# A linear attention tail behind four row scans: two key groups split into fp16 parts instead of one, and the order of the projections

## The edit

The key features of groups 3 and 2, not of 3 alone, are gathered in fp16 parts. GpSimd makes the high parts of both and the low parts of group 3; VectorE makes the low parts of group 2, behind the maxima of key group 1. The tokens of group 2 are written in parts too (a product with the 128 wide identity in place of the 64 wide one, and a copy of 256 columns in place of 128). The projections go keys 3, keys 2, queries 0, keys 0, queries 1, keys 1, queries 2, queries 3, where they went keys 3, keys 0, queries 0, keys 1, queries 1, keys 2, queries 2, queries 3; the gatherings go 0, 3 behind keys 1 and 1, 2 behind queries 2. The high parts of the queries stay at the same two places in ScalarE's order.

```diff
-PAIRED = 3
-GATHERED_AFTER = {(KEYS, 1): 0, (QUERIES, 1): PAIRED, (KEYS, 2): 1, (QUERIES, 2): 2}
+PAIRED = (3, 2)
+SINGLE = (0, 1)
+GATHERED_AFTER = {(KEYS, 1): (0, 3), (QUERIES, 2): (1, 2)}
 SLOTS = 6
-PROJECTIONS = ((KEYS, PAIRED), (KEYS, 0), (QUERIES, 0), (KEYS, 1), (QUERIES, 1), (KEYS, 2), (QUERIES, 2), (QUERIES, 3))
+PROJECTIONS = ((KEYS, 3), (KEYS, 2), (QUERIES, 0), (KEYS, 0), (QUERIES, 1), (KEYS, 1), (QUERIES, 2), (QUERIES, 3))
...
-            def parts_of_keys(d):
-
-                pool.wait_ge(elu_done, projection_of(KEYS, PAIRED, d) + 1)
-                nc.gpsimd.tensor_copy(kp_high[:, d, :], kp[:, 2 * PAIRED + d, :]).then_inc(k_high_ready, 1)
+            def high_of_keys(n, d):
+
+                pool.wait_ge(elu_done, projection_of(KEYS, PAIRED[n], d) + 1)
+                nc.gpsimd.tensor_copy(kp_high[:, n, d, :], kp[:, 2 * PAIRED[n] + d, :]).then_inc(k_high_ready, 1)
+
+            def low_of_first_keys(d):
+
                 pool.wait_ge(k_high_ready, d + 1)
-                nc.gpsimd.tensor_tensor(kp_low[:, d, :], kp[:, 2 * PAIRED + d, :], kp_high[:, d, :], ALU.subtract)\
+                nc.gpsimd.tensor_tensor(kp_low[:, 0, d, :], kp[:, 2 * PAIRED[0] + d, :], kp_high[:, 0, d, :], ALU.subtract)\
                     .then_inc(k_low_ready, 1)
...
             for d in range(2):
-                parts_of_keys(d)
+                high_of_keys(0, d)
+                low_of_first_keys(d)
+            for d in range(2):
+                high_of_keys(1, d)
             for u in range(UNITS):
                 low_of_queries(u)
...
-                by = ident_16 if NCH - 1 - n >= CH * PAIRED else halves_16
+                by = ident_16 if NCH - 1 - n >= CH * len(SINGLE) else halves_16
...
+            def gather_parts(m):
+
+                for d in range(2):
+                    if m == 0:
+                        pe.wait_ge(k_low_ready, d + 1)
+                    else:
+                        pe.wait_ge(k_low_by_dve, d + 1)
+                    for n in range(CH):
+                        high, low = (t[:, m, d, n * P:(n + 1) * P] for t in (kp_high, kp_low))
+                        token = tok_parts[:, CH * (PAIRED[m] - len(SINGLE)) + n, d]
+                        nc.tensor.matmul(gather_ps[:, 0:AUG], high, token[:, C:], start=False, stop=False, skip_group_check=True)
+                        loaded_product(gather_ps[:, 0:C], high, token[:, 0:C], False)
+                        last = nc.tensor.matmul(gather_ps[:, 0:AUG], low, token[:, C:], start=False,
+                                                stop=m == 1 and d == 1 and n == CH - 1, skip_group_check=True)
+                if m == 1:
                     last.then_inc(gather_done, 1)
...
+            def low_of_second_keys(d):
+
+                dve.wait_ge(k_high_ready, 2 + d + 1)
+                nc.vector.tensor_tensor(kp_low[:, 1, d, :], kp[:, 2 * PAIRED[1] + d, :], kp_high[:, 1, d, :], ALU.subtract)\
+                    .then_inc(k_low_by_dve, 1)
+
...
                 if (what, i) == (QUERIES, 0):
                     fold_with_norm()
+                if (what, i) == (KEYS, 1):
+                    for d in range(2):
+                        low_of_second_keys(d)
                 if (what, i) == (QUERIES, 2):
                     key_sums()
...
-                if (what, i) in ((KEYS, 1), (KEYS, 2)):
+                if (what, i) in ((KEYS, 0), (KEYS, 1)):
                     for d in range(2):
-                        high_of_queries(i - 1, d)
+                        high_of_queries(i, d)
```

More of the change, by code:

```diff
@@ L192, in build @@
         norm = sb("norm", [P, 4])
-        tok = sb("tok", [P, NCH, 2, AUG])
+        tok = sb("tok", [P, CH * len(SINGLE), 2, AUG])
         kp = sb("kp", [P, UNITS, CHUNK])
-        kp_high = sb("kp_high", [P, 2, CHUNK], F16)
-        kp_low = sb("kp_low", [P, 2, CHUNK], F16)
-        tok_parts = sb("tok_parts", [P, CH, 2, 2 * C + 1], F16)
+        kp_high = sb("kp_high", [P, len(PAIRED), 2, CHUNK], F16)
+        kp_low = sb("kp_low", [P, len(PAIRED), 2, CHUNK], F16)
+        tok_parts = sb("tok_parts", [P, CH * len(PAIRED), 2, 2 * C + 1], F16)
         qp = sb("qp", [P, UNITS, CHUNK])
@@ L272, in build @@
         q_high_by_pool = sem("q_high_by_pool")
-        k_high_ready, k_low_ready = sem("k_high_ready"), sem("k_low_ready")
+        k_high_ready, k_low_ready, k_low_by_dve = sem("k_high_ready"), sem("k_low_ready"), sem("k_low_by_dve")
         fold_row_done, fold_norm_ready = sem("fold_row_done"), sem("fold_norm_ready")
@@ L709, in wait_for_weights @@
             def wait_for_weights(what, i, w):
-                first = i == (PAIRED if what == KEYS else 0)
+                first = i == (PAIRED[0] if what == KEYS else 0)
                 if first and w is wqk_high:
@@ L755, in gather @@
                     for n in range(CH):
-                        last = nc.tensor.matmul(gather_ps[:, 0:AUG], kp[:, u, n * P:(n + 1) * P], tok[:, CH * i + n, d, :],
-                                                start=u == n == 0, stop=u == 2 * PAIRED - 1 and n == CH - 1,
+                        nc.tensor.matmul(gather_ps[:, 0:AUG], kp[:, u, n * P:(n + 1) * P], tok[:, CH * i + n, d, :],
+                                                start=u == n == 0, stop=False,
                                                 skip_group_check=True)
-                if i == PAIRED - 1:
-                    last.then_inc(gather_done, 1)
[L762 to L772, removed]
+            def gather_parts(m):
[12 more added lines that the diff above has]
+                if m == 1:
+                    last.then_inc(gather_done, 1)
             def turn_sums():
@@ L846, in _ @@
                     queries(i)
[L847 to L851, removed]
+                for group in GATHERED_AFTER.get((what, i), ()):
+                    if group in PAIRED:
+                        gather_parts(PAIRED.index(group))
+                    else:
+                        gather(group)
                 if (what, i) == (QUERIES, 0):
@@ L1186, in token_rows @@
                 m = NCH - 1 - n
-                to = tok_parts[:, m - CH * PAIRED, :, 0:2 * C] if m >= CH * PAIRED else tok[:, m, :, 0:C]
+                first = CH * len(SINGLE)
+                to = tok_parts[:, m - first, :, 0:2 * C] if m >= first else tok[:, m, :, 0:C]
                 act.activation(to, tok_ps[n % 2][:, 0:2 * to.shape[2]].rearrange("p (d c) -> p d c", d=2), ACT.Copy)\
```

## The computation

```python
def _L0_conv_ref(x, k_td, k_dt, k_lr, k_rl):     # four scans: down, up, left to right, right to left
    # each step: new = cur + relu(conv1d(prev, K)), width 9, 64 channels, 64 rows
    ...
def _L1_conv_ref(x, gn1_w, gn1_b, w_qkv, w_out, gn2_w, gn2_b):
    residual = x
    xn = group_norm(x, gn1_w, gn1_b)
    qkv = conv1x1(xn, w_qkv)
    q, k, v = jnp.split(qkv, 3, axis=1)
    q, k, v = (to_tokens(q), to_tokens(k), to_tokens(v))      # 4 heads of 32
    q = jax.nn.elu(q) + 1.0
    k = jax.nn.elu(k) + 1.0
    k_sum = k.sum(axis=2)
    kv = jnp.einsum('bhnd,bhne->bhde', k, v)
    qk_sum = jnp.einsum('bhnd,bhd->bhn', q, k_sum)
    qkv_out = jnp.einsum('bhnd,bhde->bhne', q, kv)
    out = qkv_out / (qk_sum[..., None] + EPS_ATTN)
    out = conv1x1(back_to_image(out), w_out)
    out = group_norm(out, gn2_w, gn2_b)
    return out + residual
```

## Where the time went without the edit

| | |
|---|---|
| median of 3 runs | 191.25 us (190.59 to 191.42) |
| the profiled execution, its own time | 190.85 us |
| its span, the slowest core | 189.0 us (cores: 188.4 to 189.0) |
| busy: PE (matmul) | 176.1 us, 93% |
| busy: DVE (VectorE) | 136.3 us, 72% |
| busy: ACT (ScalarE) | 107.6 us, 57% |
| busy: POOL (GpSimd) | 99.9 us, 53% |
| chain that ended last, by engine | PE 88%, DVE 4%, issue 2%, DMA 2%, POOL 1%, ACT 1% |
| granted TensorE clock, mean by core | 0.966 to 0.987 |

### One profiled run, no edit

How to read it: one execution, slowest core, us unless ns; L and a number is a source line. 1 busy time by engine, 2 the same in 40 slices (tenths; PEclk the granted TensorE clock), 3 DMA queues, 4 the chain that set the end, 5 groups by cost and what they waited for, 6 DMA issues and landing times.

```text
span 189.0 us, 10776 instructions; the slowest of 8 cores (188.4 to 189.0 us)
## 1 busy us (share of the span) xinstructions
PE 176.1 (93%) x4410; PEld 155.2 (82%) x4402; DVE 136.3 (72%) x835; ACT 107.6 (57%) x391; POOL 99.9 (53%) x346
## 2 busy tenths in 40 slices
PE   7989999999999999899999999999999999999910
PEld 2879999999898989799999998999999767965300
DVE  6656667677787877766767678778777679777871
ACT  4335675745777778534344443446454889875640
POOL 7436786948666744244444444444444319677252
PEclk9996999999999999969999999999999999999985
DMA  3333311300000000000000000030303100000007
GB/s 87 110 85 89 83 66 41 100 12 3 5 3 3 5 7 3 3 3 5 3 3 3 5 3 3 5 87 20 77 20 85 32 0 3 0 2 3 0 0 222
DMA packets 4641, 6.13 MB, mean 32 GB/s; under 512 B 944, under 2 KB 3376, under 8 KB 4592
## 3 DMA queue, kind: packets, MB, share of 16 engines
q1 hardware_dynamic: 4160, 4.86, 9.6%
q10 hardware_dynamic: 432, 0.59, 1.2%
HBM read 3.02 MB, written 1.05 MB: 22 GB/s over the span
## 4 chain that ended last, share of the span: by engine, by line
PE 88%; DVE 4%; issue 2%; DMA 2%; POOL 1%; ACT 1%; POOLq 0%; DVEq 0%
PE bank L579 22%; PE bank L608 16%; PE bank L618 13%; PE bank L595 13%; PE bank L575 9%; PE bank L756 3%; PE bank L837 2%; PE bank L727 2%; PE bank L745 2%; DMA image<-x 2%; PE bank L822 1%; PE bank L571 1%; PE bank L808 1%; PE bank L636 1%; PE bank L800 1%
## 5 line engine op out<-in xcount | busy, mean ns | idle before, releaser
L440 POOL TENSOR_TENSOR rest_ring<-image,high_ring 128x32 f32<-128x32 f32 x187 | 46.2, 247 | 48.0 <-DVE high_ring L893 45.6
L608 PE MATMUL bank<-down_ring,w_low 128*128 128x32 f16 x1260 | 69.6, 177 | 0.2 <-ACT down_ring L1160 0.2
L1160 ACT ACTIVATE down_ring<-high_ring 128x32 f16<-128x32 f16 x189 | 43.1, 228 | 45.5 <-DVE high_ring L893 40.7
L900 DVE SCALAR_TENSOR_TENSOR low_ring<-bank,rest_ring 128x32 f16<-128x32 f32 x187 | 35.9, 192 | 28.8 <-PE bank L618 22.0
L575 PE MATMUL bank<-warm 128*128 128x128 f16 x257 | 55.4, 219 | 0.0
L608 PEld LDWEIGHTS bank<-down_ring,w_low 128*128 128x128 f16 x1260 | 49.5, 96 | 0.4 <-DVE high_ring L893 0.3
L595 PE MATMUL bank<-high_ring,w_high 128*128 128x30 f16 x756 | 47.6, 177 | 0.0
L618 PE MATMUL bank<-low_ring,w_high 128*128 128x30 f16 x756 | 47.5, 177 | 0.0
L595 PEld LDWEIGHTS bank<-high_ring,w_high 128*128 128x128 f16 x756 | 32.5, 96 | 4.8 <-issue 1.4
L893 DVE SCALAR_TENSOR_TENSOR high_ring<-bank,image 128x32 f16<-128x32 f32 x187 | 34.8, 186 | 1.2 <-PE bank L595 0.9
L579 PE MATMUL bank<-high_ring,w_high 128*128 128x32 f16 x189 | 33.5, 177 | 1.9 <-issue 0.9
(11 more groups left out here) (154 smaller groups left out, 279.7 us busy)
## 6 DMA issues: line engine op xcount, KB each, us to landing
wts<-conv_w SPq DMA_DIRECT2D x3, 320.0 KB, 4.6
image<-x SPq DMA_DIRECT2D x2, 384.0 KB, 3.5
out<-rows SPq DMA_DIRECT2D x2, 256.0 KB, 3.1
out<-rows ACTq DMA_DIRECT2D x2, 256.0 KB, 3.3
low_high<-high_rows SPq DMA_DIRECT2D x6, 64.0 KB, 2.4
low_high<-low_rows SPq DMA_DIRECT2D x6, 64.0 KB, 2.5
high_ones<-high_rows SPq DMA_DIRECT2D x6, 64.0 KB, 2.0
rows_cst<-places SPq DMA_DIRECT2D x1, 256.0 KB, 3.7
```

The costliest lines, as they stand in the source:

```text
L440: nc.gpsimd.tensor_tensor(rest_ring[:, step_of(k, s) % RING, :], source_row(k, s), high_of(k, s), ALU.subtract)\
L608: nc.tensor.matmul(convolved(k, s)[:, to], w_low[:, k, d, :], down_of(*before_step(k, s))[:, of], start=False, stop=False, skip_group_chec ...
L900: nc.vector.scalar_tensor_tensor(out=low_of(k, s), in0=convolved(k, s), scalar=0.0, in1=rest_ring[:, step_of(k, s) % RING, :], op0=ALU.max ...
L1160: act.activation(down_of(k, s), high_of(k, s), ACT.Copy, scale=1.0 / LOW_SCALE).then_inc(down_ready, 1)
```

## A guess before measuring

TensorE was taken to set the pace, VectorE just behind. The split's 1.05 us saving would be lost to TensorE's idle 1.1 us and VectorE ending 0.8 to 1.9 us later: 192.8 us, range 191.4 to 193.5.

## Measured

The kernel needs nearly the same time, 0.48% more.

The changed kernel takes 192.07 us (median; 191.37 to 192.80), the kernel before 191.17 us beside it: a ratio of 1.0048, 95% interval 1.0037 to 1.0060, so 0.9 us slower. The profiled execution of the changed kernel took 191.38 us, with a span of 189.6 us on its slowest core.

A forecast was written before the change was run, and what follows sets the result against it.

The forecast's parts named there:

- TensorE waits about 1.1 us for the maxima of key group 0, behind the fold: Before the first gathering: TensorE wants these VectorE maxima near 159.7, but they end near 160.7 and 161.35; about 1.1 us idle.
- That alone leaves the key sums 0.3 to 0.4 us late: At the key sums: TensorE's idle time by itself makes them 0.3 to 0.4 us later than before, despite the split's saving.
- VectorE's differences collide with GpSimd's: Near 164 to 166: VectorE's two differences should wait for GpSimd's query differences of 1.14 us each, waiting 0.6 and 1.1 us.
- the fold was the sign of it: On VectorE: the 64x256 fold took 0.96 us, ending 0.14 us after GpSimd's difference, so it looked blocked until then.
- The collision makes the key sums up to 1.9 us late, and all that follows with them: VectorE's maxima of query group 2 end at 168.2, not 166.34: up to 1.9 us later, 0.8 after one wait.
- Without the collision 191.6 us, no measurable change: Strongest other side: VectorE ends near 166.5 and only 0.35 us is lost, 191.6 us; chance of same 0.35.
- Without the wait ahead of the gathering too, 190.2 us, 1.05 us faster: Before the first gathering: really faster would need TensorE's wait to vanish too, giving 190.2 us; chance of faster 0.05.

## Afterwards

### Why the prediction was right on the direction and the range, and where its sum was off

The prediction said 192.8 us, 1.6 us slower, with a range of 191.4 to 193.5. The kernel became 0.9 us slower, 192.07 us.

The main cause: in the new order TensorE stands waiting for results of VectorE, and VectorE, given two more instructions, is held up by GpSimd. From the first exponential of the keys to the first reciprocal the kernel takes 14.76 us where it took 13.94. The split did save 1.0 us of TensorE work (0.74 us for a group in parts, 1.73 to 1.79 in fp32), but two delays swallowed it and more. TensorE stood 0.98 us ahead of the first gathering, as the maxima of key group 0 now come behind the fold of the norms into the output weights; together with a wait of 0.3 us for accumulators that the new order also brings, it leaves the stretch 0.44 us longer than before, measured with GpSimd held back while VectorE made its differences. And the two differences collided with GpSimd's: 2.59 us for both where they take 1.29 alone, which made it 0.38 us more. With the fold put behind the maxima and GpSimd held back the stretch took 13.19 us and the kernel 190.33 us, 0.3% faster than the kernel before; with either one alone, 0.4% slower than the kernel before, no clear gain over the changed kernel's 0.48%.

Point by point:

- **TensorE waits about 1.1 us for the maxima of key group 0, behind the fold.** Right: 0.98 us. With the new order alone, and group 2 still in fp32, the same wait was 0.97 us and the kernel took 192.85 us beside 190.85 for the kernel before.
- **That alone leaves the key sums 0.3 to 0.4 us late.** Near, 0.44 us, but not by its working: an idle time of 1.1 less a saving of 1.05 leaves 0.05, and nothing stated makes up the rest. The runs show what does. The wait behind the fold costs 1.19 us and not only the 0.98 of idle time (with GpSimd held back, moving the fold took the stretch from 14.38 to 13.19 us). And TensorE waits 0.3 us more, for VectorE's maxima of query group 0, which free the accumulators of the last key projection; the prediction has no such wait. 1.19 and 0.30 less 1.05 is 0.44. That the number came close owes something to luck.
- **VectorE's differences collide with GpSimd's.** Right, and the fold was the sign of it: 0.96 us for 64x256, ending 0.14 us behind GpSimd's difference. Moved away from that difference it took 0.34 us (it reads one tensor and the new differences two, so it was a hint and no proof). The Trainium skill, "SBUF — State Buffer", section "Who interferes with whom", says that a VectorE instruction with two SBUF inputs contends with GpSimd reading SBUF; the traces agree, with 1030 and 1639 ns beside GpSimd and 686 ns alone.
- **The collision makes the key sums up to 1.9 us late, and all that follows with them.** This term was mis-sized, and it is the step that failed. I gave the differences 3.0 us from 163.9, and VectorE's maxima of query group 2 an end 13.8 us after the first exponential. Measured, the differences started 0.2 us earlier, counted from the first exponential, took 2.59 us, and the maxima ended 13.1 us after it, 1.1 us later than before. The waits were 0.5 and 1.1 us, but an instruction that had waited ended 0.55 us behind GpSimd's, and each following one started about 0.08 us before its predecessor's end (the two maxima took 1.28 us together, and a single one takes 0.69). Of the 1.1 us the sums felt 0.9, since before the change VectorE had waited another 0.16 us for the gathering.
- **Without the collision 191.6 us, no measurable change.** With GpSimd out of the way the stretch was 0.44 us longer than before, which would give that time. The runs gave 191.59 us, but beside 190.85 for the kernel before, so 0.74 us more, which is measurable (95% interval 0.2% to 0.6%); that the two figures agree is chance.
- **Without the wait ahead of the gathering too, 190.2 us, 1.05 us faster.** With both removed the kernel was 0.52 us faster, 190.33 beside 190.85, and the stretch 0.75 us shorter, as the wait of 0.3 us for the accumulators stays.
- **Chances of 0.6 for slower and 0.35 for the same.** The kernel is slower by 0.48%, and the interval, 0.37% to 0.60%, doesn't reach zero, so the direction is real. But the size, 0.9 us, lies about midway between the 0.35 us of the side without a collision and the 1.6 us forecast: the collision is real but added only 0.38 us to the stretch, and the mis-sized 1.9 us drew the forecast too far up.

### What to carry to other kernels

When a change takes work from the engine that sets the pace, write down when each of its inputs is ready in the new order: here the runner-up, VectorE, had 1.3 us of idle time left ahead of the key sums (1.16 and 0.16), and a fold that had cost nothing came to stand ahead of what TensorE needed. Before giving VectorE an instruction with two SBUF operands, look at what GpSimd does at that time; a wait of GpSimd on it, where it has slack, took 0.38 us off the stretch. Count what the new order asks of buffers in turn as well: six accumulators cost a wait of 0.3 us. And try remedies for parallel delays together: one alone gave 0.38 us, the other nothing, both 1.57 us.

### What the runs showed of the hardware

- A VectorE difference of two SBUF operands (128x512) and GpSimd's own exclude each other for nearly whole instructions, in both directions: GpSimd's took 1.60 us where it takes 1.16 when VectorE's came first. VectorE's maxima, with one operand in SBUF and one in PSUM, ran beside GpSimd's differences at their usual 0.68 us.
- Alone, the VectorE difference took 686 ns. The Trainium skill, "VectorE: DVE Perf Modes", section "The TRN2 errata", gives (N+151)/0.96 ns for an fp32 add of two tensors, which makes 691 ns for 512 elements; the trace agrees within 1%, for a subtraction written in fp16.
- A short idle time of TensorE may cost its clock. With the order alone changed, TensorE idled 0.97 us before 160.9, and on two of eight cores the granted clock later fell to half (1.2 GHz), from the window of 162 to 164 us until after 166 us. The six others had the same wait and kept their clock, so the wait alone doesn't decide it. The windows of one of them (us, busy time of PE, PEld, DVE, ACT and POOL, granted clock, DMA):

```profile
160.00:162.00 2.00, 1.10 (x10) 1.10 (x10) 1.97 (x5) 2.00 (x5) 2.00 (x2) 1.00 0.03 8
162.00:164.00 2.00, 2.00 (x34) 1.91 (x25) 1.83 (x4) 1.52 (x3) 0.93 (x2) 0.77 0.00 0
164.00:166.00 2.00, 2.00 (x8) 1.16 (x6) 0.43 (x1) 0.98 (x2) 1.35 (x2) 0.50 0.00 0
166.00:168.00 2.00, 2.00 (x17) 2.00 (x18) 0.95 (x2) 0.93 (x2) 1.00 (x1) 0.88 0.00 0
```

  These cores spanned 191.3 us, the others 189.3 to 190.1. In the kernels with this idle time single cores were now and then over 0.9 us above the kernel's median core (9 of 160 in the changed kernel, 6 of 80 with GpSimd held back, 5 of 48 with the order alone), and almost never without it (1 of 120 before, none of 40 with the fold moved and none of 40 with both). With the fold moved TensorE idles as long, 1.0 us, at a later place, so the length of an idle time alone is no rule. Such cores would explain why the time of the slowest core grew by more than the stretch. But the profiled execution of the changed kernel has no such core, so for it this is a likely cause and not a shown one.
